# A gated cross-attention block on eight cores: heads of the fold in rows of four, banks of their own in the tail, loads without a wait, and a new order of the steps

## The chip, the cores and the metric

The kernel runs on all 8 cores of one Trainium2 chip; each core does 16 of the 128 batches and shares nothing with the others. The metric is the device time of the slowest core in microseconds (us).

## The reference

Per batch there are 64 latent rows `x` and 64 context rows, each of 128 columns. The first half is a cross-attention of 16 heads of 64, the second a low-rank feed-forward; both are added through a tanh gate.

```python
x = x + tanh(g_xattn) * xattn(ctx, mask, layernorm(x))
x = x + tanh(g_ffn) * ffn(layernorm(x))

# xattn: lat = layernorm(latents), kv = [layernorm(ctx); lat] (128 rows)
q, k, v = lat @ Wq, kv @ Wk, kv @ Wv          # 16 heads of 64
out = softmax(mask(q k^T / 8)) v ; return out @ Wo
# ffn: P = x @ U1 (128 -> 32); H = gelu(P @ V1 + b1) (32 -> 512)
#      return (H @ U2) @ V2 + b2
```

## The kernel before

**Folding.** Wq and Wk of a head are multiplied once into A (128 x 128), Wv and Wo into B. `a_fold(m)` makes units 2m and 2m + 1 of A, `b_fold(m)` those of B, four heads to a unit; a unit fills one PSUM bank. Each weight tile holds two heads in the upper and lower 64 partitions, so unit n of a pair has the even or the odd heads (`of_unit`, L161 to 164), and the first t product needs units 0 and 1. The products have to be exact to float32, so ScalarE copies each result out rounded (`*_hi`) and VectorE computes what the rounding lost (`*_lo`); `split3` makes one product of three matmuls: hi x hi, lo x hi, hi x lo.

**Groups.** The 16 batches go in four groups of four (g). Per group: VectorE takes the statistics and standardises the rows (`standardise`, L1045), PE transposes them (`kv_transposes`), ScalarE scales them (`latents`, `context`), VectorE makes latT_lo (`lat_lo`), and eight t products (`t_first` in group 0, `t_beside` in the others), each for two heads, give tT = A x latents.

**Batches.** Per batch s and half h (8 heads): `scores`, `mask_half` and `max_half` on VectorE, `exp_half` on ScalarE (four exponentials with their sums), `rsum_half` on VectorE, `norm_half` on GpSimd, `p_transposes` on PE, pt_hi on ScalarE, pt_lo on VectorE, `u_half` on PE, u_hi and u_lo. Per group B turns u into y (`y_quarter`; `y_last` for the last group), and the residual is added (`add_attention`).

**Tail.** The second layer norm (`x1_*`), `x_transposes`, `r_product` (x U1), `h_half` (times V1, two of four chunks of 128), `gelu_chunk` (one chunk of 256 columns, with the bias b1 as a column), `s_product` (times U2), `s_to_sbuf`, `ffn_out` (times V2), `finish`, and the store by SP. The last group's two tiles are finished apart.

**What sets the order.** Each engine runs a list of steps written out by hand, in that order and no other: PE from L559, ScalarE from L849, VectorE from L1188, GpSimd from L1508, SP from L288. Semaphores join them. `keep_warm(n)` issues n bf16 products of 512 columns whose result nobody reads. SP issues two weight loads, then waits until wqT and wkT of the first half are there, and only then asks for mask, rows, the rows of group 1 and the rest. ScalarE's queue issues its half of group 0, the columns and wqT. `s_product` writes bank 4 in each group, `ffn_out` bank 5 but for the last tile (bank 6); so `s_product` waits for the copy before (`s_out`), and `ffn_out` for the `finish` before (`fin_done`).

## Time and profile before

| | before |
|---|---|
| median of the runs | 147.03 us (146.5 to 147.95, 3 runs) |
| the profiled execution's own time | 146.89 us |
| its span on core 2, the slowest | 145.1 us (cores: 144.2 to 145.1) |
| TensorE busy / weight loads busy | 137.2 us (95%) / 123.1 us (85%) |
| ScalarE / VectorE / GpSimd busy | 114.5 (79%) / 107.1 (74%) / 68.4 (47%) |
| warming products (bf16, 512 columns) | 18 + 3 |
| gelu on ScalarE, 256 columns | 16, of 482 ns each in the mean |
| mean granted TensorE clock of the cores | 0.993 to 1.000 |

The span runs from the first to the last instruction of the slowest core; 1.8 us of the execution lie around it. A busy PE is not PE at its peak, since matmuls are pipelined and their ends modelled. Idle time of an engine that isn't the bound costs nothing.

### The profile page before, as it was taken

What the parts mean: (1) busy time and instruction counts of PE and PEld (TensorE: products, weight loads), DVE (VectorE), ACT (ScalarE), POOL (GpSimd) and SP (SyncE); (2) the same over time, 40 slices, a digit from 0 to 9 for tenths busy, and PEclk for the clock granted to TensorE, in tenths of its full rate; (3) what the DMA queues carried; (4) which work ended last, traced back from release to release, by engine and by line L of the source; (5) the groups of instructions that cost most, each with busy time, mean ns of one, the idle gap of its engine ahead of it and who ended that gap; (6) DMA issues with size and microseconds to landing.
All of it is one profiled execution on the core that took longest, in us unless ns stands there. A gap on an engine that the chain in (4) does not pass through costs nothing.

```text
span 145.1 us, 3136 instructions; the slowest of 8 cores (144.2 to 145.1 us)
## 1 busy us (share of the span) xinstructions
PE 137.2 (95%) x1068; PEld 123.1 (85%) x1069; DVE 107.1 (74%) x279; ACT 114.5 (79%) x400; POOL 68.4 (47%) x76
## 2 busy tenths in 40 slices
PE   6966999999999999999999999999999999999971
PEld 2355989979989999999999999999999999997631
DVE  1448789999889769976887869677979493475742
ACT  1247578999999999999999979868994595577740
POOL 2213035895911899659315995724542282053000
PEclk9999999999999999999999999999999999999999
DMA  3977920004000000000000000000000000000112
GB/s 77 248 145 224 294 79 5 0 5 145 0 0 0 5 0 2 0 5 0 0 0 5 2 0 5 5 0 0 0 5 0 0 0 0 7 0 0 36 36 72
DMA packets 3295, 5.09 MB, mean 35 GB/s; under 512 B 624, under 2 KB 1776, under 8 KB 3280
## 3 DMA queue, kind: packets, MB, share of 16 engines
q1 hardware_dynamic: 2768, 4.24, 10.9%
q10 hardware_dynamic: 512, 0.66, 1.9%
q8 instruction: 8, 0.13, 0.4%
q14 instruction: 7, 0.06, 0.1%
HBM read 4.38 MB, written 0.52 MB: 34 GB/s over the span
## 4 chain that ended last, share of the span: by engine, by line
PE 87%; DVE 5%; DMA 3%; POOL 1%; issue 1%; ACT 1%; POOLq 0%; DVEq 0%; ACTq 0%
PE bank L376 20%; PE bank L317 15%; PE bank L319 14%; PE bank L318 14%; PE bank L421 10%; PE bank L459 5%; DMA raw<-kv_in 3%; PE bank L529 2%; PE bank L324 2%; PE bank L339 1%; PE bank L515 1%; PE bank L502 1%; PE bank L410 1%; DVE latT_lo L1055 1%; DVE a_lo L1060 1%
## 5 line engine op out<-in xcount | busy, mean ns | idle before, releaser
L789 ACT ACTIVATE probs<-bank,neg_max 128x128 f32<-128x128 f32 x128 | 46.2, 404 | 3.3 <-DVE neg_max L1085 3.3
L1428 POOL TENSOR_TENSOR probs<-probs,rsum 128x512 f32<-128x512 f32 x32 | 33.1, 1043 | 31.1 <-DVE rsum L1092 31.1
L376 PE MATMUL bank<-kvT,tT 128*128 128x128 f32 x256 | 33.7, 275 | 0.0
L376 PEld LDWEIGHTS bank<-kvT,tT 128*128 128x128 f32 x256 | 31.9, 191 | 2.1 <-ACT probs L789 0.7
L789 ACT ACTIVATION_READ_ACCUMULATOR probs<-bank,neg_max 128x1 f32 x128 | 31.1, 244 | 0.0
L1102 DVE TENSOR_TENSOR pt_lo<-bank,pt_hi 128x512 fp32r<-128x512 f32 x30 | 19.9, 682 | 4.0 <-ACT pt_hi L796 4.0
L1085 DVE TENSOR_REDUCE neg_max<-bank 128x4 f32<-128x512 f32 x32 | 21.9, 684 | 0.6
L770 ACT ACTIVATE tT<-bank 128x512 f32<-128x512 f32 x29 | 18.4, 635 | 4.4 <-PE bank L319 4.1
L796 ACT ACTIVATE pt_hi<-bank 128x512 fp32r<-128x512 f32 x30 | 17.7, 624 | 4.3 <-PE bank L421 3.0
L317 PE MATMUL bank<-latT_hi,a_hi 128*128 128x256 f32 x64 | 19.7, 308 | 1.0 <-DVE a_lo L1060 1.0
L1080 DVE TENSOR_TENSOR bank<-bank,mask_add 128x256 f32<-128x256 f32 x32 | 13.7, 427 | 9.2 <-PE bank L376 8.9
L319 PE MATMUL bank<-latT_hi,a_lo 128*128 128x256 f32 x64 | 18.1, 282 | 0.0
L318 PE MATMUL bank<-latT_lo,a_hi 128*128 128x256 f32 x64 | 18.0, 282 | 0.0
L1108 DVE TENSOR_TENSOR u_lo<-bank,u_hi 128x512 fp32r<-128x512 f32 x24 | 16.0, 679 | 2.3 <-ACT u_hi L806 2.3
L421 PE MATMUL bank<-ident,probs 128*128 128x128 f32 x128 | 17.7, 272 | 0.0
L806 ACT ACTIVATE u_hi<-bank 128x512 fp32r<-128x512 f32 x24 | 15.1, 632 | 0.9 <-PE bank L319 0.9
L421 PEld LDWEIGHTS bank<-ident,probs 128*128 128x128 f32 x128 | 14.8, 140 | 0.8
L317 PE MATMUL bank<-u_hi,b_hi 128*128 128x256 f32 x48 | 14.0, 293 | 0.0
L317 PEld LDWEIGHTS bank<-latT_hi,a_hi 128*128 128x128 f32 x64 | 12.2, 190 | 2.2 <-issue 1.5
L319 PE MATMUL bank<-u_hi,b_lo 128*128 128x256 f32 x48 | 13.6, 282 | 0.0
L318 PE MATMUL bank<-u_lo,b_hi 128*128 128x256 f32 x48 | 13.5, 282 | 0.0
L317 PE MATMUL bank<-pt_hi,kv_hi 128*128 128x512 f32 x30 | 13.4, 447 | 0.0
(104 smaller groups left out, 268.1 us busy)
## 6 DMA issues: line engine op xcount, KB each, us to landing
w_qk<-wkT SPq DMA_DIRECT2D x2, 256.0 KB, 4.6
w_qk<-wqT ACTq DMA_DIRECT2D x2, 256.0 KB, 5.9
w_vo<-wvT SPq DMA_DIRECT2D x1, 512.0 KB, 6.1
w_vo<-wo SPq DMA_DIRECT2D x1, 512.0 KB, 7.3
raw<-kv_in SPq DMA_DIRECT2D x1, 512.0 KB, 9.1
x<-x_in SPq DMA_DIRECT2D x1, 512.0 KB, 3.3
out<-raw SPq DMA_DIRECT2D x3, 128.0 KB, 1.8
raw<-kv_in SPq DMA_DIRECT2D x1, 256.0 KB, 4.9
```

Source lines behind the costliest of these rows:

```text
L317: pe.matmul(dst, w_hi, m_hi, start=first, stop=False)
L318: pe.matmul(dst, w_hi, m_lo, start=False, stop=False)
L319: return pe.matmul(dst, w_lo, m_hi, start=False, stop=last)
L376: mm = pe.matmul(sc_bank[h][:, n * P:(n + 1) * P], tT[:, g % 2, k, 2 * c:2 * c + 2, :].rearrange("p h q -> p (h q)"), kvT[:, g % 2, k, :], ...
L421: mm = pe.transpose(tr_bank[h][:, n * P:(n + 1) * P], probs[:, s % 2, HB * h + n, :], ident[:, :])
L770: return act.activation(tT[:, e, :, 2 * p:2 * p + 2, :].rearrange("p b h q -> p h b q"), src[:, :].rearrange("p (h b q) -> p h b q", h=2, ...
L789: mm = act.activation(probs[:, e, c, :], sc_bank[h][:, n * P:(n + 1) * P], ACT.Exp, bias=neg_max[:, e, c:c + 1], accum_out=sums[:, e, c:c ...
L796: act.activation(pt_hi[:, h * W2:(h + 1) * W2], tr_bank[h][:, :], ACT.Copy).then_inc(pT_hi_done, 1)
L1085: dve.tensor_reduce(neg_max[:, s % 2, HB * h:HB * (h + 1)], sc_bank[h][:, :].rearrange("p (n f) -> p n f", n=HB), AX_X, ALU.max, negate=Tr ...
L1102: dve.tensor_tensor(pt_lo[:, half], tr_bank[h][:, :], pt_hi[:, half].bitcast(F32), ALU.subtract).then_inc(pT_lo_done, 1)
L1108: dve.tensor_tensor(u_lo[:, e, heads, b, :], u_bank[h][:, :].rearrange("p (h q) -> p h q", q=Q), u_hi[:, e, heads, b, :].bitcast(F32), ALU ...
L1428: pool.tensor_tensor(v, v, rsum[:, s % 2, HB * h:HB * (h + 1)].unsqueeze(2).to_broadcast([P, HB, KV]), ALU.mult).then_inc(probs_done, 1)
```

## The change

- **Fold.** The host lays the weights out so that unit n holds heads 4n to 4n + 3; `of_unit` is a plain slice. A t product of an even p waits for a_lo piece p/2 alone.
- **Start.** PE: 10 warming products, `a_fold(0)`, then the transposes of group 0, each with a wait of its own (`z_first`), then 6 warming products, t products 0 and 1, and only then `a_fold(1)`. ScalarE: a_hi 0 ahead of the latents, a_hi 1 to 3 between them and the t copies; `gates()` moves in between the t copies of group 2. VectorE: a_lo 0 ahead of latT_lo.
- **Loads.** SP's wait is gone; group 1's rows come ahead of mask and rows. On ScalarE's queue wqT 0 comes ahead of the columns.
- **Bias.** b1 and its rounding rest come in as two rows more of V1 (98 rows), against rows of ones in r_stack (`bias_rows`). `gelu_half` does two chunks (512 columns) in one instruction, without a bias column. The table load comes at the first half.
- **Banks.** `s_product(3)` writes bank 2, `ffn_out(3)` bank 3; the waits on `s_out` and `fin_done` ahead of them go.
- **Order.** Most steps behind the start stand elsewhere in the lists of the four engines; the steps themselves are the same. GpSimd: `scale_rows(0)` ahead of `norm_half(0, 0)`, `b2_gate` and `ffn_hi` later.

```diff
         def of_unit(tile, n):
-            m = n // 2
-            return tile[:, :, :].rearrange("p (c e) d -> p e c d", e=2)[:, n % 2, 4 * m:4 * m + 4, :]
+            return tile[:, 4 * n:4 * (n + 1), :]
...
-        s_bank = bank[4]
-        O_BANKS = [bank[n] for n in (5, 5, 5, 5, 6)]
+        S_BANKS = [bank[n] for n in (4, 4, 4, 2)]
+        O_BANKS = [bank[n] for n in (5, 5, 5, 3, 6)]
...
-            sp.wait_ge(wqk_in[0], 32)
-            sp.dma_start(mask_u8[:, :, :].rearrange("p b f -> p (b f)"),
-                         mask).then_inc(mask_in, 16)
+            sp.dma_start(raw[:, GB:2 * GB, :], kv_in[1]).then_inc(raw_in[1], 16)
+            sp.dma_start(mask_u8[:, :, :].rearrange("p b f -> p (b f)"), mask).then_inc(mask_in, 16)
             sp.dma_start(row[:, :, :], rows).then_inc(rows_in, 16)
-            sp.dma_start(raw[:, GB:2 * GB, :], kv_in[1]).then_inc(raw_in[1], 16)
...
                 for b in range(GB):
+                    if g == 0 and b < GB - 1:
+                        pe.wait_ge(z_first, b + 1)
+                    elif g == 0:
+                        pe.wait_ge(z_done, 1)
                     mm = pe.transpose(KVT_BANKS[g][:, b * P:(b + 1) * P], raw[:, GB * g + b, :], ident[:, :])
...
-                if p % 4 == 0:
-                    pe.wait_ge(a_lo_done, p // 2 + 2)
+                if p % 2 == 0:
+                    pe.wait_ge(a_lo_done, p // 2 + 1)
...
                 if g == 0:
                     pe.wait_ge(u_hi_done, 2 * NB - 1)
-                else:
+                elif g < NG - 1:
                     pe.wait_ge(s_out, g)
...
                 if i == 0:
                     pe.wait_ge(u_hi_done, 2 * NB)
-                elif i < NG:
+                elif i < NG - 1:
                     pe.wait_ge(fin_done, i)
...
-            keep_warm(18)
+            keep_warm(10)
+            a_fold(0)
             kv_transposes(0)
-            a_fold(0)
-            a_fold(1)
-            keep_warm(3)
+            keep_warm(KEPT_WARM)
             t_first(0)
             t_first(1)
+            a_fold(1)
             t_first(2)
...
             b_fold(1)
+            p_transposes(0, 0)
             t_beside(1, 0)
-            p_transposes(0, 0)
             scores(1, 1)
...
-            def gelu_chunk(g, c):
-                if c % 2 == 0:
-                    act.wait_ge(h_done, 2 * g + c // 2 + 1)
-                if c == 0:
+            def gelu_half(g, n):
+                act.wait_ge(h_done, 2 * g + n + 1)
+                if n == 0:
                     wait(act, s_done, g - 1)
-                act.activation(gelu[:, g % 2, c, :], H_BANKS[g][c // 2][:, (c % 2) * GT:(c % 2 + 1) * GT],
-                               ACT.Gelu_apprx_tanh, bias=col[:, B1 + c:B1 + c + 1]).then_inc(gelu_done, 1)
+                act.activation(gelu[:, g % 2, 2 * n:2 * n + 2, :],
+                               H_BANKS[g][n][:, :].rearrange("p (c t) -> p c t", c=2),
+                               ACT.Gelu_apprx_tanh).then_inc(gelu_done, 1)
...
             act.dma_start(raw[DH:P, 0:GB, :], kv_in[0, DH:P, :, :]).then_inc(raw_in[0], 16)
+            act.dma_start(w_qk[:, 0, 0:NC // 2, :], wqT[0]).then_inc(wqk_in[0], 16)
             act.dma_start(col[:, :], cols).then_inc(cols_in, 16)
-            for n in range(2):
-                pairs = slice(NC // 2 * n, NC // 2 * (n + 1))
-                act.dma_start(w_qk[:, 0, pairs, :], wqT[n]).then_inc(wqk_in[n], 16)
+            act.dma_start(w_qk[:, 0, NC // 2:NC, :], wqT[1]).then_inc(wqk_in[1], 16)
             load_exp_table()
+            a_hi_part(0)
             latents(0)
-            a_hi_part(0)
+            context(0)
             a_hi_part(1)
+            t_first(0)
             a_hi_part(2)
-            gates()
             a_hi_part(3)
-            context(0)
-            t_first(0)
             t_first(2)
...
+            gelu_half(0, 0)
             load_gelu_table()
-            gelu_chunk(0, 0)
-            gelu_chunk(0, 1)
-            gelu_chunk(0, 2)
-            gelu_chunk(0, 3)
-            gelu_chunk(1, 0)
+            gelu_half(0, 1)
...
+            def bias_rows():
+
+                dve.wait_ge(t_out, NC * (NG - 1))
+                dve.memset(r_stack[R3:RV, :, :].bitcast(F32), 1.0).then_inc(bias_rows_done, 1)
...
             standardise(0)
+            a_lo_part(0)
             lat_lo(0)
-            a_lo_part(0)
             a_lo_part(1)
+            t_first(1)
             a_lo_part(2)
             a_lo_part(3)
-            t_first(1)
...
-            b2_gate()
             rstd(1)
+            scale_rows(0)
             norm_half(0, 0)
-            scale_rows(0)
+            shift_rows(0)
             norm_half(0, 1)
```

## Rows read from the trace of the kernel before

**Rows 1.** The page: busy time, share of the span, instructions of each engine

```profile
PE 137.2 (95%) x1068; PEld 123.1 (85%) x1069; DVE 107.1 (74%) x279; ACT 114.5 (79%) x400; POOL 68.4 (47%) x76
```

**Rows 2.** Windows: busy us of each engine with instructions, granted clock, DMA, core 2

```profile
15.00:130.00 115.00, 115.00 (x909) 108.75 (x908) 92.27 (x234) 100.64 (x367) 63.22 (x64) 1.00 0.06 16
...
25.00:65.00 40.00, 40.00 (x314) 37.57 (x313) 35.09 (x91) 39.80 (x151) 27.66 (x28) 1.00 0.05 15
...
135.00:140.00 5.00, 4.36 (x39) 2.88 (x43) 2.94 (x7) 3.97 (x11) 0.00 (x0) 1.00 0.08 26
```

**Rows 3.** The chain of waits: start us, us, what

```profile
37.36 0.23 PE bank L318
```

**Rows 4.** Timeline of the start, core 2: start us, us, engine line op [idle before]

```profile
4.83 0.15 PEld L557 LDWEIGHTS bank<-tT 128*128 128x128 bf16 x1 [0.28 <-issue]
...
5.26 1.63 PEld L557 LDWEIGHTS bank<-tT 128*128 128x128 bf16 x8 [0.28 <-issue]
...
7.43 1.12 DVE L1049 TENSOR_SCALAR raw<-raw,kv_mv,kv_r 128x128 f32<-128x128 f32 x4 [1.22 <-POOL kv_r L1469]
...
8.60 0.66 PE L339 MATMUL bank<-ident,raw 128*128 128x128 f32 x4 [1.22 <-DVE raw L1049]
...
9.19 2.06 PE L324 MATMUL bank<-w_qk 64*128 64x128 f32 x32
...
10.35 1.05 POOL L1473 TENSOR_SCALAR mask_add<-mask_u 128x1024 f32<-128x1024 uint8 x1 [2.96 <-DMA mask_u<-mask]
...
10.41 1.25 DVE L1055 TENSOR_TENSOR latT_lo<-kvT,latT_hi 128x256 fp32r<-128x256 f32 x1 [1.86 <-ACT kvT L758]
...
11.59 2.47 DVE L1060 SCALAR_TENSOR_TENSOR a_lo<-bank,a_hi 128x512 fp32r<-128x512 f32 x4
...
13.01 0.35 PE L317 MATMUL bank<-latT_hi,a_hi 128*128 128x256 f32 x1 [1.01 <-DVE a_lo L1060]
...
19.80 1.16 PE L324 MATMUL bank<-w_vo 64*128 64x128 f32 x16
```

**Rows 5.** Timeline of core 0, start and tail

```profile
9.66 0.43 DVE L1055 TENSOR_TENSOR latT_lo<-kvT,latT_hi 128x256 fp32r<-128x256 f32 x1 [1.87 <-ACT kvT L758]
...
10.69 1.04 POOL L1473 TENSOR_SCALAR mask_add<-mask_u 128x1024 f32<-128x1024 uint8 x1 [4.05 <-DMA mask_u<-mask]
...
11.69 0.36 PE L317 MATMUL bank<-latT_hi,a_hi 128*128 128x256 f32 x1 [0.45 <-DVE a_lo L1060]
...
138.50 0.64 PE L515 MATMUL bank<-w_qk,u_sb 128*32 128x256 f32 x8 [0.64 <-DVE kv L1177]
```

**Rows 6.** Timeline of the tail, core 2

```profile
136.58 3.03 ACT L846 ACTIVATE w_qk<-bank,col 128x256 f32<-128x256 f32 x8
...
139.81 0.64 PE L515 MATMUL bank<-w_qk,u_sb 128*32 128x256 f32 x8 [0.64 <-DVE kv L1177]
...
140.51 0.49 DVE L1177 COPY kv<-bank 128x128 f32<-128x128 f32 x2 [0.84 <-PE bank L515]
...
141.76 0.68 PE L529 MATMUL bank<-v_sb,kv 128*128 128x128 f32 x4 [0.67 <-DVE raw L1185]
```

**Rows 7.** The loads of wkT (L291) and wqT (L853), with times to landing

```profile
L291 SPq DMA_DIRECT2D w_qk<-wkT x2: 419/494/569, 1.3 to 2.0; - x2
...
DMA to landing us min/median/max: 3.8/4.6/5.5
...
L853 ACTq DMA_DIRECT2D w_qk<-wqT x2: 448/450/453, 2.2 to 2.7; - x2
...
DMA to landing us min/median/max: 5.8/5.9/6.0
```

**Rows 8.** Timeline of core 2, the first t product of group 1

```profile
24.53 0.39 PE L317 MATMUL bank<-latT_hi,a_hi 128*128 128x256 f32 x1
```

**Rows 9.** Timeline of core 2, two copies of 512 columns in a row

```profile
119.95 1.09 ACT L796 ACTIVATE pt_hi<-bank 128x512 fp32r<-128x512 f32 x2 [0.18 <-PE bank L421]
```

**Rows 10.** Timeline of core 4, weight loads of warming products

```profile
6.93 0.75 PEld L557 LDWEIGHTS bank<-tT 128*128 128x128 bf16 x4 [0.24 <-issue]
```

More of the change, by code:

```diff
@@ L627, in _ @@
             scores(7, 0)
+            scores(7, 1)
             t_beside(2, 7)
-            p_transposes(5, 1)
-            u_half(4, 1)
-            scores(7, 1)
+            y_quarter(0, 1)
+            p_transposes(6, 0)
             kv_transposes(3)
-            y_quarter(0, 1)
+            u_half(5, 0)
             scores(8, 0)
-            p_transposes(6, 0)
+            scores(8, 1)
+            u_half(5, 1)
+            p_transposes(6, 1)
+            y_quarter(0, 2)
             t_beside(3, 0)
-            u_half(5, 0)
@@ L651, in _ @@
+            t_beside(3, 4)
+            y_quarter(0, 3)
             p_transposes(8, 0)
+            t_beside(3, 5)
             u_half(7, 0)
-            t_beside(3, 4)
-            scores(10, 0)
-            u_half(7, 1)
-            y_quarter(0, 3)
-            t_beside(3, 5)
-            p_transposes(8, 1)
-            p_transposes(9, 0)
-            scores(10, 1)
+            scores(10, 1)
+            p_transposes(8, 1)
+            scores(11, 0)
+            p_transposes(9, 0)
+            y_transposes(0)
@@ L674, in _ @@
+            p_transposes(10, 1)
+            u_half(10, 0)
             scores(12, 1)
[L675 to L682 removed]
+            y_quarter(1, 2)
+            scores(13, 0)
+            p_transposes(11, 0)
+            u_half(10, 1)
+            p_transposes(11, 1)
+            x_transposes(0)
@@ L920, in _ @@
-            exp_half(6, 1)
+            gates()
+            pt_hi_half(5, 1)
+            u_hi_half(4, 1)
             t_beside(2, 7)
-            pt_hi_half(5, 0)
-            pt_hi_half(5, 1)
             exp_half(7, 0)
+            exp_half(7, 1)
+            pt_hi_half(6, 0)
             latents(3)
             context(3)
-            exp_half(7, 1)
+            u_hi_half(5, 0)
+            u_hi_half(5, 1)
+            exp_half(8, 0)
             t_beside(3, 0)
-            u_hi_half(4, 1)
@@ L976, in _ @@
             u_hi_half(11, 0)
[L977 removed]
+            exp_half(13, 1)
             pt_hi_half(12, 0)
@@ L1050, in standardise @@
                                            kv_r[:, e, b:b + 1], ALU.subtract, ALU.mult)
+                    if g == 0 and b < GB - 1:
+                        mm.then_inc(z_first, 1)
                 mm.then_inc(z_done, 1)
@@ L1531, in _ @@
             norm_half(3, 1)
+            shift_rows(1)
             norm_half(4, 0)
             norm_half(4, 1)
-            ffn_hi()
-            shift_rows(1)
-            shift_rows(2)
+            norm_half(5, 0)
             rows_hi(1)
             rows_lo(1)
-            norm_half(5, 0)
+            scale_rows(2)
+            shift_rows(2)
             norm_half(5, 1)
             rstd(3)
-            scale_rows(3)
-            rows_hi(2)
             norm_half(6, 0)
@@ L1546, in _ @@
             norm_half(7, 0)
+            rows_hi(2)
+            norm_half(7, 1)
+            scale_rows(3)
             b_sum_part(0)
-            shift_rows(3)
-            norm_half(7, 1)
+            b_sum_part(1)
+            ffn_hi()
             norm_half(8, 0)
             norm_half(8, 1)
-            b_sum_part(1)
-            rows_hi(3)
             norm_half(9, 0)
             rows_lo(2)
-            rows_lo(3)
             norm_half(9, 1)
             norm_half(10, 0)
-            b_sum_part(2)
-            b_sum_part(3)
+            shift_rows(3)
+            rows_hi(3)
+            x1_scale(0)
             norm_half(10, 1)
-            x1_scale(0)
             norm_half(11, 0)
@@ L1565, in _ @@
             norm_half(12, 0)
+            b2_gate()
+            norm_half(12, 1)
             x1_with_b2(0)
-            norm_half(12, 1)
+            rows_lo(3)
             norm_half(13, 0)
```

455 lines of the change are left out of this document (221 added, 234 removed).

## The prediction, made before the result was known

> **What bounds the kernel now.** I read the busy times of the page first, then the stretches, then start and end in order of time on two cores. TensorE has work for 137.2 of 145.1 us [rows 1]. The stretches say where the rest is: from 15 to 130 us PE is busy for 115.0 of 115 us, and from 25 to 65 ScalarE for all but 0.2 us as well, while the stretch from 135 to 140 holds 4.36 of 5 [rows 2]. One third of a t product (two matmuls of 256 columns) takes 0.23 us of the chain of waits, a product 0.70 [rows 3]. So the middle is a row of matmuls without a gap; a new order can't shorten it and can lengthen it. What can be won lies ahead of the first t product at 13.01 us and behind 130. That the start is paid one for one shows between two cores: core 0 begins its first t product 1.32 us ahead of core 2 and its last s_product also 1.31 us ahead, at 138.50 against 139.81 [rows 4, 5, 6].
>
> **Start: what is removed.** On core 2 the standardised rows start at 7.43 and take 1.12 us, the four transposes start at 8.60, when the last row is there, latT_lo at 10.41, and behind latT_lo two of the four a_lo pieces (2.47 us for four) have to be done before the first t product at 13.01 [rows 4]. Step by step:
> - The fold in rows of four heads makes a_lo piece 0 enough for products 0 and 1, and the new order computes a_hi 0 and a_lo 0 before the latents. Both a_lo pieces go from the path: 2 x 0.62 = 1.24 us less.
> - A semaphore per row lets three transposes run before the last row comes. One is left behind it: about 0.3 instead of 0.66 us, so 0.36 less.
> - latT_lo took 1.25 us on core 2, where GpSimd's mask_add ran beside it, and 0.43 us on core 0, where mask_add came later [rows 4, 5]. The mask is now asked for some 5 us sooner and lands behind about 1.7 MB. I expect it at 9 to 10 us, so mask_add touches latT_lo again in part. I take 0.65 us: 0.6 less than core 2 had, bounds 0 and 0.8.
> Together 2.2 us: first t product at about 10.8.
> - For this a_fold(0) must be over before 8.6 us. It now stands ahead of the transposes and needs wqT 0 and wkT 0. Today wkT 0 lands at 1.3 + 3.8 = 5.1 us. wqT 0, issued at 2.2 behind the small columns, lands 5.8 later, at 8.0 [rows 7]. In the new order it is issued at about 1.4, so I take 6.2 us for it, between the bounds 5.1 and 8.0. a_fold(0) takes half of 2.06 us [rows 4] and ends at 7.3. If the load comes at 8.0 instead, the fold ends at 9.1, the transposes at 9.6, and 0.7 us of the gain is gone.
>
> **Start: what is added and moved.** a_fold(1), 1.03 us, leaves the time in which PE waited and now stands between products 1 and 2, where PE has no gap. That is the price of the move: +1.03. Does product 4 then wait for a_lo 2? Products 0 and 1 run 10.8 to 12.2 (0.70 each), a_fold(1) to 13.2, a_hi 2 to 13.9, a_lo 2 (0.62) to 14.6; PE is at product 4 at 14.7. It is covered by 0.1 us, so I add nothing, and 0.5 as the bound. The two loads of w_vo, needed by b_fold at 19.8 today [rows 4], move forward with the queue; that is cover enough. Of the warming products 10 instead of 18 run ahead, in time in which PE would only wait; six (6 x 0.21 = 1.3 us) stand between the transposes and product 0, from 8.9 to 10.2, and end before latT_lo. Net gain up to b_fold: 2.2 - 1.03 = 1.15 us.
>
> **Middle.** PE work is the same. gates(), one instruction of two columns, moves from ScalarE's idle start into its full stretch. The joint that I can follow is the first: today the first t product of group 1 starts at 24.53, when its latT_lo is there [rows 8]. In the new order p_transposes(0,0) comes ahead of that product and GpSimd does scale_rows(0) ahead of norm_half(0,0), in time in which it waits anyway. But VectorE has the same row of work before latT_lo; reckoned from b_fold(1) it is done about 23.9, so the product comes only 0.6 us sooner rather than 1.15; but the four transposes, which follow it today, are then behind PE, and so 1.05 of the 1.15 is kept. What follows is a new order of some 150 steps on three full engines. Bounds: 0 (no wait, as today) and 3 us (below). I take 0.4 us lost, gates() and this and another late joint. Start and middle: 1.15 - 0.4 = 0.75 us.
>
> **Tail.** From 136.58 ScalarE does eight gelu chunks of 256 columns in 3.03 us, 0.38 each, and s_product(3) starts 0.2 us behind their end [rows 6]. The bias now comes from two rows more in v1_stack and r_stack (98 rows instead of 96: no more columns, so nothing on PE), and one instruction serves 512 columns. For 512 columns this engine's rows show 1.09 us for two, so 0.50 us after the first [rows 9]. Four halves: 4 x 0.50 + 0.1 = 2.1 instead of 3.03: 0.95 less (bounds 0.5, with 0.6 each, and 1.1). s_product(3) would then meet the copy of its bank, for which it waited 0.64 us today [rows 6]; bank 2 takes that wait away, without it half of the 0.95 would be lost. At the end ffn_out(3) waits 0.67 us today for finish(2), until 141.76, though its input was copied by 141.0 [rows 6]. With bank 3 of its own it goes on with the copy: 0.6 less. The bias memset (one instruction on two rows, in the middle of VectorE's work) and the table load, now at the first gelu half, which has waited long for its product, cost nothing: about 4 us of PE work follow it. The chain from the last residual over x1_scale(4) to r_hi(3) is untouched. Tail: 1.55, I take 1.5.
>
> **Sum.** 0.75 + 1.5 = 2.25 us, against the profiled execution's 146.89: 144.65. The median of the runs, 147.03, is 0.14 above it; I say 144.7 us.
>
> **Rivals.**
> - *The loads share.* Without the wait on SP's queue, group 1's rows, mask, rows and w_vo run beside wqT. For it: wqT 0 lands 2.9 us behind wkT 0 although both are the same size [rows 7]. Against: its two issues now go first on their queue. If wqT 0 lands at 8 or 8.5, start and middle give nothing: 146.89 - 1.5 = 145.4. Chance 0.13. The Trainium skill says (DMA: Bandwidth & Descriptors, Issuing engines are not separate DMA queues) that transfers issued from several engines run on the same 16 DMA engines and interleave. By that rule this rival is the likelier one wherever much is queued at once.
> - *The middle waits.* One exponential half late once in each of four groups by 0.6 us (one 512-column eviction [rows 9]) is 2.4 us and cancels all: about 147. Chance 0.13. The other side is the same mechanism in each of 16 batches by 0.3 us: 4.8 - 2.25 above, 149.4. ScalarE without slack from 25 to 65 speaks for it [rows 2], its slack behind 75 us against. It decides from 3.7 us of waits on. Chance 0.07.
> - *TensorE's clock falls back.* Today one warming product of 512 columns takes 0.43 us (1.2 GHz) until 5.26 and 0.21 (2.4 GHz) behind it on core 2; on core 4 that change comes at 6.93 only, after 13 of them [rows 4, 10]. Ten products end at 5.6, so on such a core they all run at the lower level, and PE then stands until the weights come. If the lower level lasts through the first t products (48 matmuls of 0.117 us, 5.6 us), each takes twice as long on half to all of the way: 2.8 to 5.6 more, 147.5 to 150.3. Against it: a gap of 1.2 us ahead of the transposes, and one of 1.0 ahead of product 0, cost core 2 nothing [rows 4]. Chance 0.07, half of it within 1% of today. The Trainium skill (TensorE: Matmul & The Clock Gate, Why this matters for your kernels) warns of idle gaps between bursts of matmuls, which is this rival.
>
> **How the numbers follow.** Forecast 0.60, loads 0.13, middle 0.20, clock 0.07. This kernel's measurement can tell about 1% from no change (145.6 and 148.5 us). Faster: the forecast's 0.60 but for 0.02, and two thirds of the loads: 0.66. Slower: 0.07 of the middle and 0.03 of the clock, less what stays under: 0.09. Within 1%: 0.25. Range: the best bounds together (latT_lo undisturbed 0.3, no loss in the middle 0.4, gelu 0.15, and together 0.4 at the joints of the tail) give 143.4, I go to 143.2; upwards it takes in loads, the cancelling middle and the lower clock: 147.6. About 0.15 stays outside. The likeliest case alone: 143.6 to 145.5.
>
> **What would show it.** Right: first t product at 10 to 11 us on most cores, b_fold near 18.6, PE at 5.00 of 5.00 from 20 to 130, four gelu halves in about 2.1 us, s_product(3) right behind s_product(2), no wait for finish(2) ahead of ffn_out(3). Wrong: a_fold(0) later than 7.5 us, six warming products at 0.43 us, idle PE in the middle behind probs, pt_lo or tT, or gelu halves of 0.7 us and more.

## The result and the profile after

The changed kernel took 148.5 us in the median (148.24 to 149.86, 5 runs), beside 147.07 (146.5 to 147.95, 5 runs) before: 1.0138 times as long, 95% interval 1.0099 to 1.0178. It is 1.4% slower (the two medians alone differ by 1.0%; two of the five times are 149.8 and 149.9), and outside the predicted range of 143.2 to 147.6. Of several kernels some executions take 162 to 165 us, with two or more cores at a mean granted clock near 0.83; all ratios here leave these out. Its profiled execution took 148.24 us, its slowest core is core 6. First the page and the windows of that core, which answer to [rows 1] and [rows 2]: busy time of each engine, then for each stretch the busy us and instructions of PE, PEld, VectorE, ScalarE and GpSimd, the granted clock, the DMA share and GB/s.

```profile
span 146.4 us, 3121 instructions; the slowest of 8 cores (144.3 to 146.4 us)
...
PE 138.8 (95%) x1064; PEld 124.2 (85%) x1064; DVE 106.5 (73%) x280; ACT 113.3 (77%) x392; POOL 68.5 (47%) x76
```

```profile
15.00:130.00 115.00, 115.00 (x914) 108.51 (x914) 92.50 (x229) 100.65 (x367) 62.48 (x62) 1.00 0.04 11
...
135.00:140.00 5.00, 4.91 (x38) 2.96 (x37) 3.79 (x13) 3.46 (x9) 1.29 (x2) 1.00 0.02 6
```

The middle is as full as before. The tail is fuller: 4.91 of 5 us, and 4.88 in the stretch from 137.5 to 142.5, which holds the same part of the work as 135 to 140 did. The windows don't say where the time was lost, since PE is full from 15 us on with the moved fold in it. I cut each profile at three points that both kernels have: the first t product, the first matmul of `b_fold`, and the end of the last attention product.

| | before | after |
|---|---|---|
| `a_fold(0)` starts, 8 cores | 8.4 to 9.2 us | 7.8 to 8.8 |
| first t product | 11.69 to 13.01 | 12.0 to 13.9 |
| `b_fold` starts, median (slowest core) | 18.8 (19.80) | 21.05 (22.26) |
| `b_fold` to the last attention product, slowest core | 112.58 | 112.63 |
| from there to the last `finish` | 10.5 | 9.1 |

On the slowest core the start loses 2.46 us where 1.15 was to be won, the middle loses 0.05, and the tail gives 1.4. Here is the start on core 6, in order of time (start, duration, engine, line, operation, count, and in brackets the idle time before it and what ended it).

```profile
1.44 4.45 PE L563 MATMUL bank<-tT 128*128 128x512 bf16 x10 [1.44 <-DVE tT L1192]
...
6.62 1.11 DVE L1046 TENSOR_SCALAR raw<-raw,kv_mv,kv_r 128x128 f32<-128x128 f32 x4 [1.22 <-POOL kv_r L1474]
...
8.78 2.08 PE L324 MATMUL bank<-w_qk 64*128 64x128 f32 x16 [2.89 <-DMA w_qk<-wqT]
...
10.89 0.60 ACT L773 ACTIVATE a_hi<-bank 128x512 fp32r<-128x512 f32 x1 [6.22 <-PE bank L324]
...
11.70 2.70 PE L563 MATMUL bank<-tT 128*128 128x512 bf16 x6
...
13.06 0.42 DVE L1054 TENSOR_TENSOR latT_lo<-kvT,latT_hi 128x256 fp32r<-128x256 f32 x1 [0.85 <-ACT kvT L764]
...
13.91 0.61 PE L317 MATMUL bank<-latT_hi,a_hi 128*128 128x256 f32 x1
```

And the same on core 7, the fastest:

```profile
8.01 1.16 PE L324 MATMUL bank<-w_qk 64*128 64x128 f32 x16 [2.12 <-DMA w_qk<-wqT]
...
9.59 1.46 PE L563 MATMUL bank<-tT 128*128 128x512 bf16 x6
...
10.47 0.57 ACT L762 ACTIVATE latT_hi<-bank,col 128x256 fp32r<-128x256 f32 x1 [0.68 <-DMA col<-cols]
...
12.01 0.39 PE L317 MATMUL bank<-latT_hi,a_hi 128*128 128x256 f32 x1 [0.95 <-DVE latT_lo L1054]
...
13.42 0.28 PE L319 MATMUL bank<-latT_hi,a_lo 128*128 128x256 f32 x1
13.62 1.16 PE L324 MATMUL bank<-w_qk 64*128 64x128 f32 x16
14.72 0.39 PE L317 MATMUL bank<-latT_hi,a_hi 128*128 128x256 f32 x1
14.94 0.28 PE L318 MATMUL bank<-latT_lo,a_hi 128*128 128x256 f32 x1
```

Four things are to be seen. **The load:** on core 6 PE ends its ten warming products at 5.9 us and stands 2.89 us for wqT, although the rows for the transposes are there at 7.7 (standardised from 6.62 on). **The clock:** the same 16 fold matmuls take 2.08 us on core 6 and 1.16 on core 7, the six warming products 2.70 and 1.46, a product every 0.43 us and every 0.22 us, the lower and the upper level (1.2 and 2.4 GHz). From the start of the fold to the first t product it is 5.13 against 4.00 us, though PE on core 7 stands for the last 0.95 of its 4.00. **The columns:** latT_hi waits 0.68 us for them on core 7, and PE then waits for latT_lo, which is made from latT_hi; on the other seven cores PE goes from the fold to the first t product without a pause. **The moved fold:** from the last matmul of product 1 to the first of product 2 it is 1.30 us instead of 0.12, and the first matmul behind it takes 0.22 to its follower instead of 0.12.

The load's own row on core 6 (ns that the issue itself took, when it was issued, and below it the us from issue to landing): wqT 0 is issued at 1.35 us and lands 7.4 later. On the eight cores it is 6.4 to 7.4 us; before, issued at 2.2, it was 5.7 to 6.2, 5.8 on core 2 [rows 7].

```profile
L856 ACTq DMA_DIRECT2D w_qk<-wqT x1: 834/834/834, 1.3 to 1.3; - x1
DMA to landing us min/median/max: 7.4/7.4/7.4
```

The granted clock by stretch of core 1 shows that its clock had risen and fell back: 1.00 from 5 to 9 us, 0.50 from 9 to 12. So it is on cores 0 to 4 (0.50 to 0.54 from 9 to 12 us); cores 5 to 7 show 1.00 in these stretches, though the fold takes 2.08 us on cores 5 and 6. The last section comes back to this.

```profile
5.00:9.00 4.00, 1.47 (x14) 0.66 (x12) 1.75 (x9) 0.00 (x0) 1.03 (x1) 1.00 0.86 207
9.00:12.00 3.00, 3.00 (x18) 1.89 (x15) 0.69 (x1) 1.61 (x4) 0.00 (x0) 0.50 1.02 308
```

The tail of core 6 answers to [rows 6]:

```profile
139.09 1.08 ACT L851 ACTIVATE w_qk<-bank 128x512 f32<-128x512 f32 x2
...
140.33 1.09 ACT L851 ACTIVATE w_qk<-bank 128x512 f32<-128x512 f32 x2 [0.15 <-PE bank L508]
140.40 0.71 PE L535 MATMUL bank<-v_sb,kv 128*128 128x128 f32 x4
...
141.05 1.07 PE L521 MATMUL bank<-w_qk,u_sb 128*32 128x256 f32 x16
...
142.23 1.16 PE L535 MATMUL bank<-v_sb,kv 128*128 128x128 f32 x8
```

Four halves in 2.33 us, 0.15 of it idle, `s_product(2)` and `(3)` as one row of 16 matmuls, `ffn_out(3)` without a wait: this looks as predicted. The experiments show that the reasons given for it were only half right.

### The profile page after: what moved, and what is told of

Same layout as the page of the kernel before. It is cut to its first block, busy times and chain, and to the rows that moved or that the text cites. A ratio compares the mean times of both kernels' runs of the same rounds, so it can differ in the third digit from the quotient of the medians.

```text
span 146.4 us, 3121 instructions; the slowest of 8 cores (144.3 to 146.4 us)
## 1 busy us (share of the span) xinstructions
PE 138.8 (95%) x1064; PEld 124.2 (85%) x1064; DVE 106.5 (73%) x280; ACT 113.3 (77%) x392; POOL 68.5 (47%) x76
## 4 chain that ended last, share of the span: by engine, by line
PE 90%; DMA 5%; DVE 1%; issue 1%; POOL 0%; ACTq 0%; POOLq 0%; DVEq 0%
PE bank L381 20%; PE bank L317 15%; PE bank L318 14%; PE bank L319 14%; PE bank L426 10%; DMA w_qk<-wqT 5%; PE bank L464 5%; PE bank L324 4%; PE bank L563 2%; PE bank L344 2%; PE bank L535 1%; PE bank L508 1%; PE bank L415 1%; PE bank L521 1%; PE bank L482 1%
## 5 line engine op out<-in xcount | busy, mean ns | idle before, releaser
L795 ACT ACTIVATION_READ_ACCUMULATOR probs<-bank,neg_max 128x1 f32 x128 | 30.2, 236 | 0.0
L1084 DVE TENSOR_REDUCE neg_max<-bank 128x4 f32<-128x512 f32 x32 | 21.8, 685 | 0.6
L776 ACT ACTIVATE tT<-bank 128x512 f32<-128x512 f32 x29 | 18.2, 628 | 4.4 <-PE bank L319 4.0
L317 PE MATMUL bank<-latT_hi,a_hi 128*128 128x256 f32 x64 | 20.2, 315 | 0.0
L426 PE MATMUL bank<-ident,probs 128*128 128x128 f32 x128 | 18.3, 273 | 0.0
L812 ACT ACTIVATE u_hi<-bank 128x512 fp32r<-128x512 f32 x24 | 14.2, 638 | 0.7 <-PE bank L319 0.5
L317 PE MATMUL bank<-pt_hi,kv_hi 128*128 128x512 f32 x30 | 12.9, 431 | 0.0
## 6 DMA issues: line engine op xcount, KB each, us to landing
raw<-kv_in SPq DMA_DIRECT2D x1, 512.0 KB, 10.9
```

The lines of the kernel that those rows point to most:

```text
L317: pe.matmul(dst, w_hi, m_hi, start=first, stop=False)
L426: mm = pe.transpose(tr_bank[h][:, n * P:(n + 1) * P], probs[:, s % 2, HB * h + n, :], ident[:, :])
L776: return act.activation(tT[:, e, :, 2 * p:2 * p + 2, :].rearrange("p b h q -> p h b q"), src[:, :].rearrange("p (h b q) -> p h b q", h=2, ...
L795: mm = act.activation(probs[:, e, c, :], sc_bank[h][:, n * P:(n + 1) * P], ACT.Exp, bias=neg_max[:, e, c:c + 1], accum_out=sums[:, e, c:c ...
L1084: dve.tensor_reduce(neg_max[:, s % 2, HB * h:HB * (h + 1)], sc_bank[h][:, :].rearrange("p (n f) -> p n f", n=HB), AX_X, ALU.max, negate=Tr ...
```

## The experiments

The theory after the result: the start loses by three things, the late wqT (SP's wait is gone, so more transfers run beside it), the lower clock (ten warming products, then a pause), and `a_fold(1)` between products. The rivals: the new order of the middle, and a fold that is late for another cause. e1, e2, e3 and after are the four combinations of the wait and the warming products.

### e1: the wait put back

```diff
+            sp.wait_ge(wqk_in[0], 32)
             sp.dma_start(raw[:, GB:2 * GB, :], kv_in[1]).then_inc(raw_in[1], 16)
```

> The kernel after, with SP's wait for the first halves of wqT and wkT put back ahead of group 1's rows; still 10 warming products. Theory (the loads share the DMA engines, and so wqT 0 lands at 8.0 to 8.8 us; the clock falls only because PE then stands for 2 to 3 us): wqT 0 lands at 6.3 to 7.0 us, a_fold(0) starts there, PE stands for about 1 us, the warming products behind the transposes take 0.21 us each on all cores, first t product at 10.7 to 11.2 us, span of the slowest core about 143.5, time about 145.5. Rival (the clock falls because only 10 products run, whatever the gap): a_fold(0) starts as early, but takes 2.1 instead of 1.1 us on several cores, first t product at 12 and later, time about 147.

Measured: 147.71 us, 1.0062 times before (1.0035 to 1.0089). The fold starts at 6.6 to 7.9 us (median 7.4) instead of 7.8 to 8.8, and `b_fold` at 20.0 in the median instead of 21.05. wqT 0 lands 5.2 to 6.5 us after its issue. So the transfers behind the removed wait cost the fold about 0.9 us. The time is above both the theory's 145.5 and the rival's 147: the load came as the theory said, but the clock isn't mended by it. The fold itself runs at 2.4 GHz on six cores. Core 6 is one of the other two:

```profile
7.93 2.08 PE L325 MATMUL bank<-w_qk 64*128 64x128 f32 x16 [2.05 <-DMA w_qk<-wqT]
...
10.85 2.77 PE L564 MATMUL bank<-tT 128*128 128x512 bf16 x6
```

And core 4, one of the six:

```profile
7.28 1.16 PE L325 MATMUL bank<-w_qk 64*128 64x128 f32 x16 [1.39 <-DMA w_qk<-wqT]
...
8.87 1.46 PE L564 MATMUL bank<-tT 128*128 128x512 bf16 x6
```

Core 4 works at 2.4 GHz from the fold on, core 6 at 1.2 GHz until behind its warming products. On cores 1, 2 and 7 the fold takes 1.16 to 1.25 us and the six products behind it 2.6 to 2.8. The wait alone doesn't mend the clock: it is low somewhere ahead of the first t product on five cores, against seven without the wait.

### e2: 18 warming products, no wait

```diff
-            keep_warm(10)
+            keep_warm(18)
```

> The kernel after, with 18 warming products instead of 10; the loads without the wait. Theory (two causes that add): a_fold(0) still starts at 8.0 to 8.8 us, for the load, but takes 1.1 us on every core; first t product at 12.0 to 12.4 us, time about 147.2, 1.3 us below the kernel after. Rival (the clock is all): time about 145.5. Rival (the load is all): time as the kernel after, 148.5.

Measured: 146.61 us, 1.001 (0.9982 to 1.0039). The fold takes 1.16 us and the six products 1.46 on all eight cores. The first t product comes at 11.0 to 12.6 us, `b_fold` on the slowest core at 20.72 instead of 22.26. Against the same kernel with ten that is 1.3% of the time, where the wait alone gave 0.8% (e1): of these two the clock is the larger term. The time lies between the theory's 147.2 and the rival's 145.5. The eight products do two things at once: PE works until 7.2 to 8.2 us, and the pause behind it is 0 to 1.3 us instead of 1.9 to 2.9. No run has 18 products and a long pause, so which of the two keeps the clock up isn't told apart. Core 7:

```profile
1.44 6.56 PE L563 MATMUL bank<-tT 128*128 128x512 bf16 x18 [1.44 <-DVE tT L1192]
7.93 1.16 PE L324 MATMUL bank<-w_qk 64*128 64x128 f32 x16
...
9.52 1.46 PE L563 MATMUL bank<-tT 128*128 128x512 bf16 x6
```

### e3: both

```diff
+            sp.wait_ge(wqk_in[0], 32)
...
-            keep_warm(10)
+            keep_warm(18)
```

> The kernel after with both: SP's wait put back and 18 warming products. Theory: a_fold(0) starts when the warming products end, 7.4 us (8.2 on cores whose clock rises late), the transposes end at about 9.0, first t product at 10.8 to 11.2 us, start and middle 1 us shorter than in the kernel before, tail 1.4 us shorter: time about 144.9 to 145.4. Rival (the new order of the start is itself slower): first t product no earlier than 11.7, time 146 or more.

Measured: 146.79 us, 0.9998 (0.9973 to 1.0022): beside e2 the wait brings nothing that can be told in the time, and the rival came true, not the theory (144.9 to 145.4). The stages show a gain in the median that the slowest core doesn't have: `b_fold` starts at 21.05 us in the median (22.26 on the slowest core) in the kernel after, 20.0 (21.8) in e1, 20.2 (20.7) in e2 and 19.6 (20.7) in e3. One reason stands in the rows: on core 0 the 18 products run until 8.1 us and the fold follows them at once. So it is on five cores; on cores 2, 4 and 7 the fold still waits 0.2 to 0.8 us for the load. With 18, the warming holds the fold up where the load did (7.3 to 8.6 us on the cores); with ten, the clock is lost.

```profile
1.44 6.69 PE L564 MATMUL bank<-tT 128*128 128x512 bf16 x18 [1.44 <-DVE tT L1193]
8.06 1.16 PE L325 MATMUL bank<-w_qk 64*128 64x128 f32 x16
```

Clock and load being mended, the kernel is as fast as before, though its tail is 1.4 us shorter. So the start has a third cost: from the first t product to `b_fold` 8.15 us instead of 6.80.

### e4: the kernel before without its wait

```diff
-            sp.wait_ge(wqk_in[0], 32)
```

> The kernel before, with nothing changed but SP's wait for the first halves of wqT and wkT taken away. Theory (the loads share): wqT 0, issued at 2.2 us behind the columns, lands later than the 8.0 us of before, at 9 to 9.7, and a_fold(0) starts there instead of at 8.4 to 9.2; all that follows is 0.3 to 0.9 us late: time about 147.6. Rival (the share of the engines costs nothing, the load is slow for itself): a_fold(0) at 8.4 to 9.2 as before, time 147.0.

Measured: 146.97 us, 1.0015 (0.9993 to 1.0038). wqT 0 lands 6.1 to 7.8 us after its issue instead of 5.7 to 6.2, but in the old order the transposes stand ahead of the fold, so PE has something to do: the fold starts at 8.6 to 9.9 instead of 8.4 to 9.2 us, and `b_fold` comes 0.3 later in the median. A delay of this kind costs 0.65 us in the median of `b_fold` where the fold stands first and the clock is kept up (e2 against e3), 1.0 with ten warming products (the kernel after against e1, the clock's share in it), and about 0.3 where the fold stands second. In the stages the load comes later, as the theory said; in time e4 can't be told from before, as the rival said.

### e5: `a_fold(1)` back ahead of the t products

Beside e3; the five warming products that filled its place go.

```diff
-KEPT_WARM = 6
+KEPT_WARM = 1
             a_fold(0)
             kv_transposes(0)
+            a_fold(1)
             keep_warm(KEPT_WARM)
             t_first(0)
             t_first(1)
-            a_fold(1)
```

> The kernel after with SP's wait, 18 warming products, and a_fold(1) again ahead of the first t product (one warming product behind it instead of six). Theory (a_fold(1) between products 1 and 2 costs all its time and a wait behind it, 8.15 us from the first t product to b_fold in every core against 6.80 before): that stretch falls to 6.8 to 7.1 us and the first t product comes no more than 0.3 us later, so b_fold 1.0 us earlier and time about 145.7. Rival (a_fold(1) then waits for wqT 1 and holds back the first t product by as much as it saves): first t product 1 us later, time about 146.7.

Measured: 145.37 us, 0.9871 (0.9827 to 0.9915), near the theory's 145.7. First t product to `b_fold`: 7.03 us instead of 8.15; `b_fold` at 18.2 in the median (19.6 in e3). The second fold takes the place of filler, and the first t product comes no later for it (11.1 us in the median, 11.4 in e3). That is the third cost, and it is a plain one: work moved out of a stretch filled with warming products into a full one. By time it is as large as the clock's, 1.3%. The 0.23 us that are left over 6.80 stand at product 4, which follows its forerunner 0.23 us behind instead of 0.12 and takes 0.22 to its own next matmul; they are gone in e6 (6.8 us), where a_hi 2 and a_lo 2 are made ahead of the first t copies. The two folds on core 0, both ahead of the first t product (10.77 us):

```profile
7.39 1.16 PE L325 MATMUL bank<-w_qk 64*128 64x128 f32 x16 [0.15 <-DMA w_qk<-wqT]
9.06 1.16 PE L325 MATMUL bank<-w_qk 64*128 64x128 f32 x16
```

### e6: the transposes first again

Beside e5: the old order of the start on PE, ScalarE and VectorE, with the new layout of the fold, the wait, and the new tail.

```diff
 PE
-            a_fold(0)
             kv_transposes(0)
+            a_fold(0)
             a_fold(1)
 ScalarE
-            a_hi_part(0)
             latents(0)
+            a_hi_part(0)
             context(0)
             a_hi_part(1)
-            t_first(0)
             a_hi_part(2)
+            t_first(0)
 VectorE
-            a_lo_part(0)
             lat_lo(0)
+            a_lo_part(0)
             a_lo_part(1)
-            t_first(1)
             a_lo_part(2)
+            t_first(1)
```

> As e5, and besides the transposes of group 0 again ahead of a_fold(0), as before, so that a late load doesn't hold them up (latents and lat_lo ahead of a_hi 0 and a_lo 0; a_hi 2 ahead of the first t copy). Theory (in the new start the fold, waiting for wqT 0 or for the warming products, holds back rows that have been ready since 8 us): transposes at 7.7 to 8.4 us, first t product at 10.2 to 11.5 us, b_fold at 17.2 to 18.6, 1.2 us earlier than in the kernel before; with the tail's 1.4 time about 144.2. Rival (the first t product waits for a_lo 0 behind the late load anyway): first t product at 11.5 and later, time 145 to 145.7.

Measured: 0.9836 (0.9773 to 0.9899), with 144.66 and 144.78 us, two executions only, the fastest version here and near the theory's 144.2, though its interval overlaps that of e5. First t product at 10.8 to 11.2 us on all cores, `b_fold` at 17.9 in the median, 18.68 on core 6:

```profile
7.78 0.60 PE L345 MATMUL bank<-ident,raw 128*128 128x128 f32 x4
...
8.31 2.06 PE L325 MATMUL bank<-w_qk 64*128 64x128 f32 x32
8.56 0.56 ACT L763 ACTIVATE latT_hi<-bank,col 128x256 fp32r<-128x256 f32 x1 [3.90 <-DMA col<-cols]
...
9.62 0.43 DVE L1055 TENSOR_TENSOR latT_lo<-kvT,latT_hi 128x256 fp32r<-128x256 f32 x1 [1.72 <-ACT kvT L765]
...
18.68 1.16 PE L325 MATMUL bank<-w_vo 64*128 64x128 f32 x16 [0.85 <-DMA w_vo<-wo]
```

The transposes start when the rows are there, the load comes in meanwhile, the two folds (32 matmuls) follow each other, and latT_lo is ready before a_lo 0. Two loads show now: the columns behind wqT 0 (8.5 us), and w_vo, behind the wait, which holds `b_fold` for 0.85 us on this core.

### e7: the tail alone

The kernel before with the rows of the bias, the gelu halves and the banks of the change, and nothing of its start or order but `bias_rows`.

```diff
-        s_bank = bank[4]
-        O_BANKS = [bank[n] for n in (5, 5, 5, 5, 6)]
+        S_BANKS = [bank[n] for n in (4, 4, 4, 2)]
+        O_BANKS = [bank[n] for n in (5, 5, 5, 3, 6)]
...
-            def gelu_chunk(g, c):
+            def gelu_half(g, n):
```

> The kernel before with the tail of the change alone: bias as rows of V1, gelu in halves, banks 2 and 3; start, loads and middle as before. Theory (the tail's gain stands by itself): from the last attention product to the last finish 9.1 us instead of 10.5, time about 145.3 (before 146.7). Rival (the tail gains only with the new order in front of it): time 146.2 or more.

Measured: 146.09 us, 0.9933 (0.9897 to 0.997). Last attention product to last `finish`: 9.1 us instead of 10.5, as in after; `b_fold` at 18.9 in the median, as before. The tail gives its 1.4 us by itself. But the time is only 1.0 us shorter (interval 0.4 to 1.5): from `b_fold` to the last attention product it takes 112.9 us on all cores instead of 112.6. In the old order of the middle these edits cost 0.3 us there; with the new order, in the kernel after, it is 112.6 again. e12, with the banks alone, keeps 112.6, so it is the bias rows or the halves; which of the two, no run shows.

### e8: the change with one bank again

```diff
-        S_BANKS = [bank[n] for n in (4, 4, 4, 2)]
-        O_BANKS = [bank[n] for n in (5, 5, 5, 3, 6)]
+        S_BANKS = [bank[n] for n in (4, 4, 4, 4)]
+        O_BANKS = [bank[n] for n in (5, 5, 5, 5, 6)]
...
-                elif g < NG - 1:
+                else:
                     pe.wait_ge(s_out, g)
...
-                elif i < NG - 1:
+                elif i < NG:
                     pe.wait_ge(fin_done, i)
```

> The kernel after, with bank 4 for every s_product and bank 5 for ffn_out(3) and the two waits back. Theory (banks 0.6 us, gelu halves 0.8 us of the tail's 1.4): from the last attention product to the last finish 9.7 to 10.1 us instead of 9.1. Rival (the banks are worth nothing, gelu alone sets the end): 9.1 to 9.2 us.

Measured: the profiled execution took 149.76 us, and its tail 10.5 us on all cores, as before the change, although the four halves take 2.32 us; theory (9.7 to 10.1) and rival (9.1) both missed. Core 0:

```profile
139.87 1.09 ACT L851 ACTIVATE w_qk<-bank 128x512 f32<-128x512 f32 x2 [0.15 <-PE bank L508]
...
140.59 0.64 PE L521 MATMUL bank<-w_qk,u_sb 128*32 128x256 f32 x8
...
141.30 0.42 DVE L1181 COPY kv<-bank 128x256 f32<-128x256 f32 x1
...
141.87 0.64 PE L521 MATMUL bank<-w_qk,u_sb 128*32 128x256 f32 x8 [0.64 <-DVE kv L1181]
...
143.82 0.68 PE L535 MATMUL bank<-v_sb,kv 128*128 128x128 f32 x4 [0.67 <-DVE raw L1189]
```

The gelu is done at 140.96, and `s_product(3)` waits for the copy of its bank all the same, until 141.87; then `ffn_out(3)` waits 0.67 for `finish(2)`, as in [rows 6]. `s_product(2)` and `(3)` start 1.28 us apart, to the hundredth as before (138.53 and 139.81), and `s_product(2)` starts 6.16 us behind the last attention product in before, after and here, so the faster gelu moves neither. Alone it gives nothing, not half of its 0.95. From the trace of before, core 2:

```profile
138.53 0.64 PE L515 MATMUL bank<-w_qk,u_sb 128*32 128x256 f32 x8
```

### e9: the change with gelu in chunks of 256 columns, without the bias column

```diff
-                act.activation(gelu[:, g % 2, 2 * n:2 * n + 2, :],
-                               H_BANKS[g][n][:, :].rearrange("p (c t) -> p c t", c=2),
-                               ACT.Gelu_apprx_tanh).then_inc(gelu_done, 1)
+                for c in range(2):
+                    mm = act.activation(gelu[:, g % 2, 2 * n + c, :], H_BANKS[g][n][:, c * GT:(c + 1) * GT],
+                                        ACT.Gelu_apprx_tanh)
+                mm.then_inc(gelu_done, 1)
```

> The kernel after, with each gelu half again as two instructions of 256 columns (bias still from the rows of V1, banks 2 and 3 kept). Theory (in the kernel after s_product(2) is set by the chain of PE and copies, 6.16 us behind the last attention product, with and without the halves; the halves only let s_product(3) follow it at once): s_product(2) stays at 6.1 to 6.2, s_product(3) waits for gelu until about 7.3, last finish 9.7 us behind the last attention product instead of 9.1. Rival (the banks are all of the 1.4 us): last finish at 9.1 as in the kernel after.

Measured: the profiled execution took 147.66 us, and its tail stays at 9.1 on all cores, as the rival had it (the theory said 9.7). Core 5:

```profile
135.73 2.45 ACT L852 ACTIVATE w_qk<-bank 128x256 f32<-128x256 f32 x8
...
137.69 1.19 PE L521 MATMUL bank<-w_qk,u_sb 128*32 128x256 f32 x16
```

Eight chunks take 2.45 us, 0.31 each, where eight with the bias column take 3.03, 0.38 each [rows 6]. Four halves take 2.33, with 0.15 of it spent waiting for PE, so 0.12 less from start to end and about 0.27 less of work. So of the 0.7 us that ScalarE wins, 0.58 comes from the bias column's removal and 0.12 from the wider instruction, and this 0.12 doesn't reach the end. The Trainium skill (ScalarE: Activation LUTs, What ACT_TABLE_LOAD costs) says that a pointer operand as bias makes an ACTIVATE some 93 ns longer than an immediate one. The rows here agree about: 0.07 us each, back to back.

### e10: the columns ahead of wqT 0

Beside e6.

```diff
-            act.dma_start(w_qk[:, 0, 0:NC // 2, :], wqT[0]).then_inc(wqk_in[0], 16)
             act.dma_start(col[:, :], cols).then_inc(cols_in, 16)
+            act.dma_start(w_qk[:, 0, 0:NC // 2, :], wqT[0]).then_inc(wqk_in[0], 16)
```

> As e6, with the columns again ahead of wqT 0 on ScalarE's queue. Theory (in e6 latT_hi waits for the columns, 0.35 us on most cores, while a_fold(0) has time): latT_lo 1.8 instead of 2.16 us behind the transposes, a_fold(0) at most 0.3 us later, first t product 0.2 to 0.3 us earlier than in e6; b_fold doesn't follow, since it waits for w_vo at 17.6 to 18.7. Time as e6 within 0.3 us, 0.984 of before. Rival (a_fold(0) becomes the late one): first t product later than in e6, ratio 0.987 and more.

Measured: 0.9879 (0.9835 to 0.9924), from 144.56, 144.74 and 145.54 us, as the rival had it. latT_hi no longer waits for the columns. But on core 6 the fold starts at 8.67 instead of 8.31 us, and the first t product, which waits 0.60 us for a_lo 0, at 11.33 instead of 10.96; on the cores it is 10.9 to 11.3. `b_fold` at 18.3 in the median of cores 2 to 7, whose granted clock is 1.00. The wait for the columns in e6 was hidden behind the fold: no gain, and at most a small loss that the intervals don't tell.

### e11: and without SP's wait

Beside e10.

```diff
-            sp.wait_ge(wqk_in[0], 32)
```

> As e10, without SP's wait, so that w_vo comes earlier and wqT later. Theory (b_fold waits for w_vo in e6 and e10, and with the transposes in front a late wqT 0 costs less than in the kernel after): wqT 0 lands at 9 us or later, first t product 0.3 to 0.8 us later than in e10, and what b_fold no longer waits (0.2 to 0.9) is lost again: ratio 0.984 to 0.990. Rival (w_vo is the bound, the wait costs): b_fold earlier than in e10, ratio 0.980.

Measured: 145.86 us, 0.9966 (0.9929 to 1.0004), slower than theory (0.984 to 0.990) and rival (0.980) said. `b_fold` no longer waits for w_vo, but both folds wait for their weights on core 6, 0.27 and 0.80 us, and the first t product comes at 11.35 to 11.96 us:

```profile
8.84 1.16 PE L324 MATMUL bank<-w_qk 64*128 64x128 f32 x16 [0.27 <-DMA w_qk<-wqT]
...
10.80 1.16 PE L324 MATMUL bank<-w_qk 64*128 64x128 f32 x16 [0.80 <-DMA w_qk<-wqT]
```

The wait on SP's queue is worth 0.9% beside e10. wqT 0 lands 5.9 to 7.0 us after its issue instead of 5.6 to 6.5, which I read as the wait keeping the bandwidth for the weights that are needed first. But the stages show less than the time: `b_fold` starts at 18.6 in the median, 0.3 later than in e10. In three of the eleven executions behind the ratio (146.86, 147.1, 147.3) one core has a mean granted clock of 0.985 to 0.988 and a span of 145.1 to 145.5 us, where no other core in the eleven is above 144.3. The kernel after shows the same clock on its cores that were at 1.2 GHz for a while in the start; without these three the mean falls from 146.0 to 145.6 us. So about a third of the 0.9% may be the clock again, in spite of 18 warming products; that is an inference from these means, since the profiled execution isn't one of the three.

### e12: the banks alone

The kernel before with `S_BANKS` and `O_BANKS` of the change, the two waits gone for the last group, and the gelu left in chunks with the bias column.

```diff
-        s_bank = bank[4]
-        O_BANKS = [bank[n] for n in (5, 5, 5, 5, 6)]
+        S_BANKS = [bank[n] for n in (4, 4, 4, 2)]
+        O_BANKS = [bank[n] for n in (5, 5, 5, 3, 6)]
```

> The kernel before with nothing but the banks of the change: s_product(3) in bank 2, ffn_out(3) in bank 3, without the two waits; gelu in 16 chunks with its bias column, as before. Theory (the banks give the gain, but the chunks with a bias column, 0.38 us each, then hold s_product(3): they end 0.6 us behind the place that bank 2 opens): last finish 9.6 to 9.8 us behind the last attention product, against 10.5 before and 9.1 with the whole tail; time 0.8 us below before. Rival (the banks are all): 9.1 us, time 1.4 below.

Its two times (147.59 and 147.92) show no gain: core 6 alone had its first rows late in the profiled one, and its span ended 4.0 us behind the last `finish`, where before it was 2.2 to 2.8. The stages decide. The tail takes 9.6 us on all cores, 0.9 less than before and as the theory had it. Core 0:

```profile
137.63 0.64 PE L515 MATMUL bank<-w_qk,u_sb 128*32 128x256 f32 x8
...
138.75 0.64 PE L515 MATMUL bank<-w_qk,u_sb 128*32 128x256 f32 x8 [0.48 <-ACT w_qk L846]
...
139.32 1.20 PE L529 MATMUL bank<-v_sb,kv 128*128 128x128 f32 x8
```

With its own bank `s_product(3)` comes 1.12 us behind `s_product(2)` instead of 1.28, and now waits for the gelu; `ffn_out(3)` follows `ffn_out(2)` without a wait. The banks give 0.9 us; 0.16 of it is had at `s_product(3)`, so the rest should be bank 3's, though no run has it alone. Only then does the faster gelu give its 0.5.

## Why the prediction was wrong

- **The load (the step that failed first).** "I take 6.2 us for it, between the bounds 5.1 and 8.0." The fold started at 7.8 to 8.8 us, 8.3 in the median, around the upper bound of 8.0 and beyond it, and later than the 7.5 that I had named as a sign of being wrong. The term was too small by 2.1 us, for two reasons. The row of 5.8 us from issue to landing [rows 7], counted from the new issue at 1.4, gives 7.2 and not 6.2: for the last us I had no row, and in e1, with the wait, the fold starts at 7.4 in the median. And that row was taken while SP's wait kept the rest back; e1 prices the wait at 0.9 us of the fold's start. This was my first rival, at 0.13; it gave 145.4 because I let it cost only what start and middle would have won. The rule of the Trainium skill (DMA: Bandwidth & Descriptors, Issuing engines are not separate DMA queues) that transfers of all engines interleave on 16 DMA engines agrees: in the same order on its own queue wqT 0 took 6.4 to 7.4 us to land without SP's wait and 5.2 to 6.5 with it.
- **The clock.** The rival with 0.07 and "2.8 to 5.6 more" came true on most cores, but with a smaller price: 1.13 us up to the first t product between cores 6 and 7, and 1.3% of the time between after and e2. The six warming products all took 0.43 us on three cores and some of them did on four more, my other sign of being wrong. The lower clock ended before or in the first t products, not behind them. The step that failed is "10 instead of 18 run ahead, in time in which PE would only wait". What the eight did was more than to fill time: with them the clock stayed at 2.4 GHz on all cores (e2), without them PE stood 1.9 to 2.9 us and the clock was low on seven. The Trainium skill (TensorE: Matmul & The Clock Gate, Why this matters for your kernels) warns of idle gaps between bursts of matmuls, and the rows agree in kind: the clock is back at 1.2 GHz after pauses of 2.2 to 2.9 us on cores 0 to 4, and in e1 after pauses of 1.7 to 2.1 us on cores 1, 2 and 7. The length of the pause alone doesn't sort the cores, as the last section shows.
- **`a_fold(1)`.** The forecast of 1.03 with no wait for a_lo 2 was right in kind; it measured 1.35, 1.10 for the matmuls, about 0.2 at the two joints and 0.05 at product 4. The cause of the joints is open: a follower 0.22 us behind instead of 0.12 is also seen in e5 at product 4, where no fold stands ahead.
- **What was to be won.** The two a_lo pieces left the path, and latT_lo took 0.42 to 0.43 us on all cores, since `mask_add`, which started at 10.5 to 12.9 us where the mask was expected at 9 to 10, was over before it or began behind it. That was luck: only cores 1 and 2 had a slow latT_lo before, and in e2 it is back at 0.9 to 1.1 us on five cores. But the chain moved with its head: ScalarE makes a_hi 0 ahead of the latents, and a_hi 0 has to wait for the late fold; on core 7 it then waits for the columns, which stand behind wqT 0. Of the forecast 2.2 us nothing was left: the fastest core (12.01) is 0.3 behind the best core of before. e6 shows that the layout in the old order, with the wait and 18 warming products, gives 10.8 to 11.2: the value that I had predicted, by another way.
- **Middle.** 0.4 lost was forecast, about 0.05 was lost. The middle as a rival fell. e7 shows that bias rows and halves, which I had at nothing there, cost 0.3 us in the old order, so the new order earns about as much; that the two come out near nothing is luck.
- **Tail.** 1.5 was forecast, 1.4 measured. The total was right by luck, its parts were not: the banks give 0.9 and the gelu 0.5, not 0.6 and 0.95, and the gelu's share comes from the bias column and not from the wider instruction. In the sum "half of the 0.95 would be lost" without bank 2; e8 lost all of it.
- **The sum.** −2.46 of the start instead of +1.15, −0.05 instead of −0.4, and +1.4 in the tail, of which 0.2 went to a later store: 1.3 us longer, as the profiled executions have it (148.24 − 146.89 = 1.35). In the working itself 2.2 − 1.03 is 1.17 and not 1.15, and the best bound counts 0.3 for latT_lo where the bounds leave 0.2; neither matters. Two rivals came together, and each of my cases had only one. I take them to be linked, a late load making a longer pause; for this speak seven cores with a low clock against five in e1, but a shorter pause alone didn't mend it.

## What to carry to other kernels

Work that waits for a load shouldn't stand, in an in-order queue, ahead of work whose input is already there; put the ready work first and let the load come in meanwhile (e4; e6 against e5 points the same way, 0.3 us of `b_fold` in the median and 0.7 on the slowest core, with lists of other engines moved too). A wait on a DMA queue may be there for the transfers of the other queues, so a landing time read from the trace holds only with the same transfers beside it. Filler that looks idle may be what keeps the clock up until the first real work; and a faster producer pays only after its consumer has a buffer of its own.

## What I had not expected

- The clock of neighbouring cores parts ways after the same work. With ten warming products and a pause, in e1, cores 0, 3 and 4 went on at 2.4 GHz after pauses of 0.7 to 1.4 us, cores 5 and 6 worked at 1.2 GHz after 1.4 and 2.05 us, and cores 1, 2 and 7 fell to 1.2 GHz at the end of the fold or behind it. On the last three the granted clock from 9 to 12 us is 0.50; on cores 5 and 6 it reads 1.00 although the fold takes 2.08 us. I read these as not yet risen, since the record shows no change; the duration of an instruction is the safer sign. Nor does the pause decide: in e9 core 6 stood 2.46 us behind its ten products and still worked at 2.4 GHz, longer than the 1.67 us after which core 2 of e1 fell back. What settles which core does what stays open.

```profile
8.36 1.16 PE L324 MATMUL bank<-w_qk 64*128 64x128 f32 x16 [2.46 <-DMA w_qk<-wqT]
```

- A gelu of 256 columns out of PSUM costs 0.38 us back to back with a bias column and 0.31 without.
- Removing one wait delayed a load issued before everything that the wait held back: from 6.5 to 7.4 us between issue and landing on core 6 (e1 against after), from 5.9 to 6.9 in the median.
